# Moving the sentinel fill of the sorted records from the setup phase to the rank phase of a graph network kernel

## The diff under test

The 32 transfers and the wait for them leave SyncE's program of the setup phase. The transfers are issued in SyncE's program of the rank phase, behind the store of the zeros, and awaited as the last thing in that program. The tile of sentinels, which was freed after the setup, stays allocated until the sort phase is over, so the tiles allocated behind it lie 5824 bytes further in each partition. The semaphore that told SyncE that the sentinels were written is gone, as a barrier now lies between.

```diff
 # setup_phase
-                sp.wait_ge(s_sentinel, 1)
-                for k in range(0, SLOTS, FILL):
-                    sp.dma_start(d.sorted1.rearrange("(p k) w -> p k w", p=P)[:, k:k + FILL, :], s.sentinel1[:, :, :]).then_inc(s_fill, 16)
                 sp.wait_ge(s_h, 2)
                 put_table(sp, d.table, tab[:, :, :], W0, s_out)
                 sp.wait_ge(s_out, 16)
-                sp.wait_ge(s_fill, 16 * (SLOTS // FILL))
...
-                dve.memset(s.sentinel1[:, :, F + TILE_S:F + TILE_S + 1], NOWHERE).then_inc(s_sentinel, 1)
+                dve.memset(s.sentinel1[:, :, F + TILE_S:F + TILE_S + 1], NOWHERE)
...
 # rank_phase
+        s_fill = sem("fill")
...
             @block.sync
             def _(sp):
                 sp.dma_start(d.zeros.rearrange("(p a) -> p a", p=P), s.zeros[:, 0:U * ATTR]).then_inc(s_zero, 16)
+                for k in range(0, SLOTS, FILL):
+                    sp.dma_start(d.sorted1.rearrange("(p k) w -> p k w", p=P)[:, k:k + FILL, :], s.sentinel1[:, :, :]).then_inc(s_fill, 16)
                 sp.wait_ge(s_tile, 1)
...
                 sp.wait_ge(s_zero, 16)
+                sp.wait_ge(s_fill, 16 * (SLOTS // FILL))
...
 # build
-            with nc.sbuf_tensor("sentinel1", [P, FILL, EDGE], F32) as s.sentinel1:
-                setup_phase(nc, s, d)
+            s.sentinel1 = ss("sentinel1", [P, FILL, EDGE])
+            setup_phase(nc, s, d)
```

More of the change, by code:

```diff
@@ L198, in setup_phase @@
         s_blank = sem("s_blank")
-        s_sentinel = sem("s_sentinel")
-        s_fill = sem("s_fill")
         s_edges = sem("s_edges")
```

## The computation

```python
h = jnp.maximum(_layernorm(x), 0.0)
x = x + _L0_gnn_ref(h, src, dst, ...)     # two layers of x @ W_self + mean(x[src] by dst) @ W_neigh + b
h = jnp.maximum(_layernorm(x), 0.0)
x = x + _L1_gnn_ref(h, edge_weight1, ..., src, dst, edge_type_8)   # relation weights, segment_sum
h = jnp.maximum(_layernorm(x), 0.0)
x = x + _L2_gnn_ref(h, edge_index, edge_attr_40, edge_weight, ...) # gate * h[dst], segment_sum by src
h = jnp.maximum(_layernorm(x), 0.0)
x = x + _L3_gnn_ref(h, edge_weight1, src, dst)                     # softmax over the edges of dst
```

## Baseline

| what | us |
|---|---|
| median of 3 runs | 7093.44 |
| the profiled execution's own time | 7100.33 |
| its span | 7098.5 |
| setup phase, until VectorE starts the rank phase | 115.14 |
| rank phase, until VectorE starts the sort phase | 115.14 to 216.57 |

### Profiler output for the unedited kernel

One profiled execution on the slowest core, in us unless ns is written; L12 is line 12 of the kernel. 1 busy time (PEld: TensorE's weight loads), 2 busy tenths in 40 slices (PEclk: granted clock), 3 DMA queues, 4 the chain that ended last, 5 costly groups with the idle time before them and its releaser, 6 DMA issues. The chain is left out here.

```text
span 7098.5 us, 95387 instructions
## 1 busy us (share of the span) xinstructions
PE 4295.2 (61%) x21707; PEld 3657.6 (52%) x21713; DVE 3081.5 (43%) x8742; ACT 760.5 (11%) x1705; POOL 4260.5 (60%) x4362
## 2 busy tenths in 40 slices
PE   3465666455555677777767777766666654333333
PEld 1343444344444577777646676655555554333333
DVE  5565666555555455555425555552222212222222
ACT  2222222000000111111110000001111000000000
POOL 0577777777777577777507777753222100777776
PEclk9766666555555555555555555555555555555555
DMA  6111111321111211111211111124444321111112
GB/s 167 35 38 38 38 38 39 46 44 39 39 39 39 31 38 38 38 38 37 32 40 20 20 20 20 20 21 133 129 131 123 107 71 55 39 39 39 39 39 37
DMA packets 490705, 360.86 MB, mean 51 GB/s; under 512 B 378243, under 2 KB 421118, under 8 KB 490421
## 3 DMA queue, kind: packets, MB, share of 16 engines
q0 software_dynamic: 132672, 166.85, 12.3%
q1 hardware_dynamic: 354545, 192.05, 10.5%
q10 hardware_dynamic: 3460, 1.63, 0.1%
HBM read 273.28 MB, written 86.95 MB: 51 GB/s over the span
## 5 line engine op out<-in xcount | busy, mean ns | idle before, releaser
L922 POOL DMA_INDIRECT sum_rows<-table,sum_stage x2496 | 2417.9, 969 | 1222.8 <-issue 688.1
L1048 PE MATMUL sum_acc<-sum_scaled,sum_onehot 128*128 128x48 f32 (+1 forms) x3328 | 806.4, 417 | 910.6 <-DVE sum_scaled L966 910.6
L1048 PEld LDWEIGHTS sum_acc<-sum_scaled,sum_onehot 128*128 128x128 f32 x3328 | 741.4, 328 | 1004.0 <-issue 1004.0
L1048 PE MATMUL sum_acc<-sum_rows,sum_onehot 128*128 128x49 f32 x3328 | 806.3, 417 | 685.5 <-DMA sum_rows<-table,sum_stage 685.4
L1048 PEld LDWEIGHTS sum_acc<-sum_rows,sum_onehot 128*128 128x128 f32 x3328 | 741.3, 328 | 821.7 <-issue 821.7
L922 POOL DMA_INDIRECT sum_rows<-table_r,sum_stage x832 | 790.5, 950 | 467.4 <-issue 252.8
L808 POOL DMA_INDIRECT sorted<-edge,at x816 | 796.0, 975 | 279.3 <-issue 255.1
L937 DVE TENSOR_SCALAR sum_onehot<-iota,edge 128x128 f32<-128x128 f32 x3328 | 769.0, 309 | 144.5 <-DVE edge_top L960 59.9
L1243 PE MATMUL gated_acc<-gated_window,gated_onehot 128*128 x1440 | 430.9, 300 | 313.2 <-issue 313.2
L890 ACT CAST sum_stage<-edge 128x4 int32 (+1 forms) x832 | 162.6, 197 | 3535.9 <-PE sum_acc L1048 3435.3
L1019 PE MATMUL sum_side<-max_rows,ident 128*128 x1664 | 424.8, 437 | 0.0
(11 more groups left out here) (340 smaller groups left out, 5443.3 us busy)
## 6 DMA issues: line engine op xcount, KB each, us to landing
gated_window<-parts SPq DMA_DIRECT2D x90, 588.0 KB
sum_rows<-table,sum_stage POOLq DMA_INDIRECT x2496
parts<-gated_parts SPq DMA_DIRECT2D x52, 588.0 KB
gated_lanes<-lane_rows SPq DMA_DIRECT2D x52, 512.0 KB
sorted<-sentinel SPq DMA_DIRECT2D x32, 728.0 KB, 13.3
gated_gate<-sorted SPq DMA_DIRECT2D x52, 384.0 KB, 5.6
attr<-in_edge_attr_dram SPq DMA_DIRECT2D x100, 160.0 KB
sum_rows<-table_r,sum_stage POOLq DMA_INDIRECT x832
```

What stands on the lines that cost most here:

```text
L922: pool.indirect_dma_start(rows[h][:, u, :], None, table, bass.IndirectOffsetOnAxis(ap=stage[h][:, u:u + 1], axis=0)).then_inc(s_rows[h], 16)
L1048: last = pe.matmul(acc[:, bass.ds(tiles[u], 1), 0:used], onehot[h][:, u, :], scaled[h][:, u, 0:used], start=False, stop=False, skip_group_ ...
```

## On the chip

The kernel now needs 0.60% less time.

The changed kernel took 7051.36 us (median of 4 runs, 7049.70 to 7054.19) against 7094.19 us (median of 4, 7092.03 to 7098.39) for the kernel before. That is 42.8 us less, a ratio of 0.9940 with a 95% interval of 0.9928 to 0.9952. The two profiled spans differ by 46.1 us: 42.4 are there when the sort phase starts, and 3.7 arise in the long stretch behind it.

What follows compares the result with a forecast made beforehand. The prediction took VectorE's idle time at the end of setup, held open by SyncE's fill, as the bound. Idle 43.4 less barrier 1.3 removes 42.1 us from 7093.4, giving 7052 us, range 7043 to 7064.

Steps and rivals of the forecast that it cites:

- The idle time was taken as the gain: Setup to rank phase: VectorE's 43.4 us idle, less 1.3 for the barrier, is removed, 42.1 us; later phases run unchanged but earlier.
- The fill alone holds the boundary: End of setup: SyncE's 32 fills, with the table store behind them, keep the block open until 114.1 us.
- sent the store out first at about 50 us: Setup: the table store, 1.2 MB at some 400 GB/s, goes out ahead of the fills and lands well before 71.8 us.
- The barrier: Setup to rank phase: the same barrier still costs 1.1 to 1.5 us, so the rank phase starts at about 73 us.
- The fill would fit under the rank phase: Rank phase: fill issued from about 73.5 us, landed near 133, SyncE's next store due at 164, some 30 us in hand.
- The rival, that the fill's traffic slows the compute: Rank phase: 58 us of work beside the fill takes twice as long, giving 7109 us; chance of slower 0.01.
- The few us allowed for buffers at other addresses and for the granted clock: Later phases: the same work 42 us earlier, with a few us allowed for moved buffers and the granted clock falling elsewhere.

## Review

### Why the prediction was right, and where its reasons were thin

**The main cause.** The setup phase ends at a barrier, and it could not close before SyncE had issued 32 fills and everything it had sent had landed, near 114 us, while VectorE was done at 71.76 us. With the fills in the rank phase, VectorE's idle time at the boundary falls from 43.38 to 0.85 us, 42.5 us, and the median falls by 42.8 us (7094.19 to 7051.36). The forecast was 7052 us, a removal of 42.1. That the medians meet the idle time to 0.3 us is closer than these runs can tell and in part luck: the four runs of the kernel before spread over 6.4 us, and the interval of the ratio is 17 us wide. The profile is firmer, with the sort phase 42.4 us earlier.

**The idle time was taken as the gain.** This held. The rank phase started 42.5 us earlier and the sort phase 42.4 us earlier. From there to the end the two profiled executions took 6881.9 and 6878.3 us, and the other four profiled kernels 6877.3 to 6882.8, so the 3.7 us between the two lie within the spread.

**"The fill alone holds the boundary" was too simple.** As the cause of the whole delay the fill was named rightly: with it gone from the setup, nothing else held VectorE. But it holds in three ways, and the prediction did not tell them apart: its landing is waited for, the table store queued behind it lands late, and its issuing keeps SyncE from arriving at the barrier. The last thing to land was the store, 4.2 us behind the fill. When only the wait for the fill was moved, the kernel took 7098.2 us beside 7098.5 for the kernel before: the table store, queued behind the fill, was waited for until the same moment (20.3 us). When the store was sent first and the wait moved, the kernel took 7080.8 us, and the rank phase started at 97.80 us, because SyncE was still issuing fills until 96.76. So of the 42.5 us at the boundary, 17.3 belong to data in flight (the fill and the store behind it) and 25.2 to issuing, counted in that order; in the order of the kernel before, issuing ended at 93.87 us, 22.1 us after VectorE. The forecast was right because the change removes all three at once: the prediction sent the store out first at about 50 us (it went at 50.10 and had landed by 56.3) and moved issuing and landing together.

**Issuing is work that a barrier waits for.** The Trainium skill, on its page "DMA: Bandwidth & Descriptors", section "Issuing engines are not separate DMA queues", states that the time to initiate a DMA on the sequencer is usually small relative to the DMA itself. Here it was not small: 32 transfers took 46.08 us to issue with the store ahead of them, where the same 23.9 MB at about 414 GB/s take 58 us to move. That issue time alone kept the barrier shut for 25 us.

**The barrier.** It was estimated at 1.1 to 1.5 us from the gap of the kernel before. With the fill gone, VectorE's gap there was 0.85 us. It is the one number of the sum that fell outside its bounds, and too small to matter.

**The fill would fit under the rank phase.** This held. It ran at full rate from 73 to about 131 us and its last bytes had moved by about 134.5 (forecast: landed near 133), and the next transfer of the phase was due at 163.68 us (forecast 164). That leaves 29 us in hand, where the forecast had some 30. That it is free because it fits, and not because the queue has nothing to lose, is shown by doubling it: the sort phase then started at 202.21 us instead of 174.14, and the time rose by about 26 us over the change. The 23.9 MB added take 58 us to move, of which some 30 were hidden, about the slack.

**The rival, that the fill's traffic slows the compute.** It was priced at 7109 us and did not happen. The rank phase's work from VectorE's first operation to the store of the chunk tiles, code loading and all, took 91.03 us beside the fill and 90.98 without it. The nine compares of `match_d` took 3176 ns each in the mean beside the fill and 3171 without it, the copies of ScalarE 669 and 668, the matmuls 245 and 245. Even with twice the fill, under 410 GB/s for the whole 91 us, VectorE was busy for 73.45 us, against 73.47 in the same stretch of the kernel before. The few us allowed for buffers at other addresses and for the granted clock were not needed: with the tile kept allocated and nothing else changed the kernel took 7099.5 us beside 7098.5 (ratio 1.0001, 0.9991 to 1.0010), and the mean granted clock was 0.538 before and 0.535 after.

### What to carry to other kernels

Where a phase ends at a barrier, subtract the last compute from the first compute behind it, then ask of the idle time which of three things holds it: a landing that is waited for, a small transfer queued behind a large one, or the issuing itself. Removing one of them may give nothing, as the next one holds just as long: here the wait alone gave 0 us, the wait and the queueing together 17.7 us, and all three 42.8. Move bulk transfers that nobody needs soon into a phase that computes and leaves its queue idle, and check the slack against the next small transfer on the same queue: the data has to be through before that one is due, not before the phase ends.

### What was not expected of the hardware

- The time SyncE needs to issue the same 32 transfers of 728 KB was not fixed: 40.83 us in the kernel before, 42.70 in the rank phase, 46.08 behind the table store. With the fill doubled the first two took 0.42 and 0.45 us, those up to the thirtieth mostly about 1.25 us, and from 110 us on mostly 1.5 to 1.8, with single ones of 3.8 to 4.5 between. The mean there, 1.9 us for each, is near the 1.8 us that 728 KB take to move at 414 GB/s, so I read it as the queue being full; no run tested that by itself.
- The fill moved at 404 to 418 GB/s in slices of 3.4 us. The Trainium skill, on its page "DMA: Bandwidth & Descriptors", section "Where 436 GB/s comes from", gives 435.2 GB/s as the ceiling of the 16 ports. The trace agrees with it as a ceiling, at about 95% of it; single slices of 0.4 us show up to 466 GB/s, but no longer stretch does.
- The trains of transfers ended with a tail: after about 115 us of full rate the doubled fill went on for 5 us at 15 to 58 GB/s, and a 4 KB store queued behind it landed only then. The single fill of the change had one of 3 us, at 23 to 47 GB/s. What makes the tail was not tested.
